# Statistics one step sooner, elu from h + 1, and the second attention's values as stationary column tiles

**Profiler page.** The page is one execution under the profiler, slowest core; times in us unless marked ns, Lnnn a source line. Parts: engine busy times, 40 slices in busy tenths (PEclk is TensorE's granted clock), DMA queues, the critical chain, the costliest instruction groups (busy, mean ns, idle before and its releaser), DMA issues. The chain is left out here.

```text
span 1494.7 us, 38546 instructions
## 1 busy us (share of the span) xinstructions
PE 1251.3 (84%) x10397; PEld 1168.4 (78%) x10450; DVE 1217.1 (81%) x4789; ACT 1040.4 (70%) x3702; POOL 859.9 (58%) x1034
## 2 busy tenths in 40 slices
PE   5888888722999999978999898888883199999998
PEld 4677677612999999976788788878872199999997
DVE  3788888844999999974778999999966199999997
ACT  4877777601666666655999999999971066666665
POOL 2247777767555555543344777777756355555554
PEclk9999999755999999996999999999975599999999
DMA  7401010151222222228000000000002322222221
GB/s 202 105 14 32 32 36 31 37 90 37 71 67 68 74 66 72 64 53 245 28 1 2 23 22 20 22 24 23 22 25 60 72 61 63 71 71 68 69 72 36
DMA packets 118592, 84.09 MB, mean 56 GB/s; under 512 B 23575, under 2 KB 109867, under 8 KB 118384
## 3 DMA queue, kind: packets, MB, share of 16 engines
q1 hardware_dynamic: 96240, 45.45, 12.4%
q0 software_dynamic: 18112, 34.27, 7.2%
q10 hardware_dynamic: 4032, 1.91, 0.9%
HBM read 43.44 MB, written 41.63 MB: 57 GB/s over the span
## 5 line engine op out<-in xcount | busy, mean ns | idle before, releaser
L868 ACT ACTIVATE hh<-bank,wst 128x128 f32<-128x128 f32 x1240 | 353.7, 368 | 186.1 <-PE bank L706 186.1
L706 PE MATMUL bank<-xsT,wst 128*128 128x128 f32 x2480 | 331.9, 277 | 0.0
L718 PE MATMUL bank<-experts,hh 128*128 x2480 | 328.9, 275 | 1.1 <-ACT hh L868 1.1
L456 POOL DMA_INDIRECT rows_by_pair<-X,idx_rows x256 | 256.4, 1002 | 99.2 <-issue 97.0
L706 PEld LDWEIGHTS bank<-xsT,wst 128*128 128x128 f32 x2480 | 305.5, 194 | 0.0
L718 PEld LDWEIGHTS bank<-experts,hh 128*128 128x128 f32 x2480 | 303.2, 193 | 1.5 <-issue 1.5
L774 ACT ACTIVATE ps<-es,negm 128x128 f32<-128x128 f32 x640 | 249.0, 403 | 7.6 <-DVE es L958 7.6
L478 POOL DMA_INDIRECT out_dram<-yo,xs x155 | 160.6, 1036 | 145.9 <-issue 78.9
L478 POOL DMA_INDIRECT between_blocks<-yo,xs x155 | 161.8, 1044 | 139.6 <-DVE yo L1275 73.8
L604 PE MATMUL bank<-hsb,pT 128*128 128x32 f32 (+1 forms) x1280 | 177.3, 285 | 0.8 <-ACT pT L784 0.8
L1252 DVE TENSOR_SCALAR xsn<-xs 128x128 f32<-128x128 f32 x310 | 110.2, 355 | 83.2 <-DMA xs<-rows_by_pair 64.7
(11 more groups left out here) (153 smaller groups left out, 2497.8 us busy)
## 6 DMA issues: line engine op xcount, KB each, us to landing
xs<-rows_by_pair SPq DMA_DIRECT2D x310, 66.5 KB
X<-in_x_dram SPq DMA_DIRECT2D x32, 256.0 KB, 3.8
X<-between_blocks SPq DMA_DIRECT2D x32, 256.0 KB, 3.9
experts<-in_L_ffn_W_dram SPq DMA_DIRECT2D x32, 128.0 KB, 2.5
rows_by_pair<-X,idx_rows POOLq DMA_INDIRECT x256, 2.4
between_blocks<-yo,xs POOLq DMA_INDIRECT x155
out_dram<-yo,xs POOLq DMA_INDIRECT x155
rows_by_pair<-no_row SPq DMA_DIRECT2D x29, 66.5 KB
```

Of the source, the lines that this page charges most:

```text
L456: pool.indirect_dma_start(rows_dram, bass.IndirectOffsetOnAxis(ap=idx_rows[l][:, n:n + 1], axis=0), X[:, n, :], None).then_inc(scattered, 16)
L706: mm = pe.matmul(HH_[k][:, c * P:(c + 1) * P], wst[k][:, c // 2, (c % 2) * P:(c % 2 + 1) * P], xsT[k % 2][:, :], start=True, stop=True)
L718: mm = pe.matmul(y, hh[k % 2][:, 2 * e + c, :], w2_c.rearrange("p a d -> p (a d)"), start=(c == 0), stop=(c == 1))
L868: ins = act.activation(hh[k % 2][:, c, :], HH_[k][:, c * P:(c + 1) * P], func, bias=wst[k][:, c // 2, HID + c % 2:HID + c % 2 + 1])
```

**Starting point.**

| | before |
|---|---|
| time, median of 3 runs | 1497.46 us (1493.42 to 1498.78) |
| the profiled execution's own time | 1496.5 us |
| its span | 1494.7 us |
| busy: TensorE | 1251.3 us (84%) |
| busy: VectorE | 1217.1 us (81%) |
| busy: ScalarE | 1040.4 us (70%) |
| busy: GpSimd | 859.9 us (58%) |
| mean granted TensorE clock | 0.919 |

**Computes.**

```python
x = x + gat(layernorm(x), adj, W, a)           # layer 0: one head; layer 1: four heads of 32
x = x + experts(layernorm(x), gate, W1, b1, W2, b2)   # 8 experts, the best two of each row

def gat(x, adj, W, a):                         # for each head
    h = x @ W
    e = leaky_relu((h @ a1)[:, :, None] + (h @ a2)[:, None, :], 0.2)
    p = softmax(where(adj > 0, e, -9e15))
    return elu(p @ h)                          # elu(v) = v if v > 0 else exp(v) - 1

def experts(x, ...):                           # sum over the two best experts
    return sum(weight_e * (act(x @ W1_e + b1_e) @ W2_e + b2_e))
    # layer 0: relu, and the two weights sum to 1; layer 1: gelu, softmax over all eight
```

**Change tried.**

- Both layers: the statistics of a group's rows, and what GpSimd makes of them, are done one step earlier (a step -1 is put ahead of the loop). ScalarE's scaling of the rows in layer 0 moves ahead of the copy of the second transposes; GpSimd's scaling in layer 1 moves ahead of the inverse deviations.
- Both layers: the copy of h out of PSUM adds 1, so that the weighted mean is h' + 1. Elu + 1 is then max(h' + 1, min(exp((h' + 1) - 1), 1)): one pass of ScalarE (the exponential) and one of VectorE. The negated minimum on ScalarE is gone. In layer 0 the 1 is taken away as the residual is added; in layer 1 it is left in, and 1 is taken off the second biases of layer 0 so that layer 1's rows come in smaller by 1.
- Layer 1: a head's values (128x32) are the stationary operand and its turned probabilities (128x128) move; the four heads write four groups of 32 rows of one PSUM bank. ScalarE copies the finished bank to SBUF, TensorE turns it back with four transposes in the next step, and VectorE weighs it from there.

```diff
-    MOMENTS = NQ + 5
+    MOMENTS = NQ + 6
...
+        minus_one = sb("minus_one", [P, 1])
...
+        oT = two("oT", [P, QG * P])
...
+            pool.memset(minus_one[:, :], -1.0)
...
             def deviations(l, t, lo, hi):
 
-                n = l * MOMENTS + t + 1
+                n = l * MOMENTS + t + 2
...
             def add_elu(q):
 
                 rows = X[:, QG * q:QG * q + QG, 0:P]
-                pool.wait_ge(elu_done, q + 1)
+                pool.wait_ge(elu_done, NQ + q + 1)
...
             for l in range(2):
-                for t in range(NQ + 11 + 2 * l):
-                    first, second = t < NQ, 0 <= t - 5 - l < NQ
+                for t in range(-1, NQ + 11 + 2 * l):
+                    first, second = t + 1 < NQ, 0 <= t - 5 - l < NQ
                     if l and second:
                         add_elu(t - 6)
                     if l and 0 <= t - 2 < NQ:
                         split_sums(t - 2)
+                    if l and 0 <= t < NQ:
+                        scale_rows(t, mv[(t - 1) % RQ][:, 0, :, :])
                     if first or second:
                         deviations(l, t, 0 if first else 1, 2 if second else 1)
-                    if first and l:
-                        scale_rows(t, mv[t % RQ][:, 0, :, :])
                     if second:
                         q = t - 5 - l
...
@@ -593,16 +597,30 @@
                     k = ph % 2 if l == 0 else u % 2
                     if u == 0:
                         pe.wait_ge(h_copied, G + 1)
-                        wait(pe, hp_done, G - 1)
+                        if l:
+                            wait(pe, oT_copied, q)
+                        else:
+                            wait(pe, hp_done, G - 1)
                     pe.wait_ge(pT_copied, n + 1)
                     for i in range(4):
                         p_i = pT[k][:, i * P:(i + 1) * P]
                         if l == 0:
                             c = slice(i * P, (i + 1) * P)
+                            mm = pe.matmul(O_[ph % 2][:, c], p_i, hsb[ph][:, c], start=True, stop=True)
                         else:
+                            rows = slice(i * hs, (i + 1) * hs)
                             c = slice(u * P + i * hs, u * P + (i + 1) * hs)
-                        mm = pe.matmul(O_[ph % 2][:, c], p_i, hsb[ph][:, c], start=True, stop=True)
+                            mm = pe.matmul(O_[0][rows, u * P:(u + 1) * P], hsb[ph][:, c], p_i, start=True, stop=True)
                     mm.then_inc(o_done, 1)
+
+                def turn_back(t, j):
+                    if not there(t, 5, NQ):
+                        return
+                    pe.wait_ge(hp_done, NQ + t - 5)
+                    pe.wait_ge(oT_copied, t - 4)
+                    for g in range(QG):
+                        mm = pe.transpose(O_[1][:, g * P:(g + 1) * P], oT[(j - 1) % 2][:, g * P:(g + 1) * P], ident[:, :])
+                    mm.then_inc(turned_back, 1)
...
@@ -661,6 +679,7 @@
                                 scores(t, j, u)
                             turn(t, j, u)
                             if u == 0:
+                                turn_back(t, j)
                                 transposes2(late[0])
                                 ranks(late[0])
...
                 def copy_h(t, j):
                     if there(t, 1, NQ):
                         act.wait_ge(h_done, l * NQ + t)
-                        act.activation(hsb[(j - 1) % 4][:, :], H_[:, :], ACT.Copy).then_inc(h_copied, 1)
+                        act.activation(hsb[(j - 1) % 4][:, :], H_[:, :], ACT.Copy, bias=1.0).then_inc(h_copied, 1)
...
-                def negated_min(t, j):
+                def copy_oT(t, j):
+                    if there(t, 4, NQ):
+                        act.wait_ge(o_done, NQ + (t - 3) * QG)
+                        act.activation(oT[j % 2][:, :], O_[0][:, :], ACT.Copy).then_inc(oT_copied, 1)
+
+                def exp_less(t, j):
 
                     if there(t, 4, NQ):
                         act.wait_ge(hp_done, l * NQ + t - 3)
-                        if l:
-                            act.wait_ge(resid_done, NQ + t - 5)
-                        act.activation(mn[j % 2][:, :], hp[j % 2][:, :], ACT.Relu, scale=-1.0).then_inc(mn_done, 1)
-
-                def exp_neg(t, j):
-                    if there(t, 4, NQ):
-                        act.wait_ge(mn_done, l * NQ + t - 3)
-                        act.activation(ex[j % 2][:, :], mn[j % 2][:, :], ACT.Exp, scale=-1.0).then_inc(ex_done, 1)
+                        act.activation(ex[j % 2][:, :], hp[j % 2][:, :], ACT.Exp,
+                                       bias=minus_one[:, :]).then_inc(ex_done, 1)
 
                 def scale_rows(t):
                     if l == 0 and there(t, 0, NQ):
                         act.wait_ge(rstd, t + 1)
                         for g in range(QG):
                             ins = act.activation(xn[t % 2][:, g, :], graph(t, g, 0, P), ACT.Identity,
-                                                 scale=mv[t % RQ][:, 0, g, 1:2])
+                                                 scale=mv[(t - 1) % RQ][:, 0, g, 1:2])
...
@@ -822,16 +840,17 @@
                         copy_xT(t, j)
                         rectify(t, j, 0)
                         exp_logits(t)
-                        negated_min(t, j)
-                        exp_neg(t, j)
+                        exp_less(t, j)
                         copy_h(t, j)
                         exps(t, j, 0)
+                        scale_rows(t)
                         copy_x2T(t)
-                        scale_rows(t)
                     else:
                         late = later(l, t, j, B)
                         for u in range(4):
                             rectify(t, j, u)
+                            if u == 3:
+                                copy_oT(t, j)
                             exps(t, j, u)
                             copy_pT(t, j, u)
                             if u == 0:
@@ -840,9 +859,8 @@
                                 copy_xT(t, j)
                                 exp_logits(late[0])
                             elif u == 2:
-                                negated_min(*late[0:2])
                                 copy_partsT(t, j)
-                                exp_neg(*late[0:2])
+                                exp_less(*late[0:2])
                             else:
                                 copy_sums(t, j)
                                 copy_h(t, j)
@@ -907,28 +925,28 @@
...
-                def row_stats(t, j, B, i):
-
-                    q = t - (5 + l) * i
+                def row_stats(t, i):
+
+                    q = t - (5 + l) if i else t + 1
                     if not 0 <= q < NQ:
                         return
                     if i == 0:
-                        dve.wait_ge(x_in[j], (B + (l * NB + 1)) * 16)
+                        dve.wait_ge(x_in[q % RQ], (q // RQ + (l * NB + 1)) * 16)
                     else:
                         dve.wait_ge(resid_done, l * NQ + q + 1)
                     for g in range(QG):
-                        ins = dve.bn_stats(st[j][:, i, g, :], graph(q, g, 0, P))
+                        ins = dve.bn_stats(st[t % RQ][:, i, g, :], graph(q, g, 0, P))
                     ins.then_inc(stats_done, 1)
 
-                def row_moments(t, j):
-
-                    lo, hi = 0 if there(t, 0, NQ) else 1, 2 if there(t, 5 + l, NQ) else 1
+                def row_moments(t):
+
+                    lo, hi = 0 if there(t, -1, NQ) else 1, 2 if there(t, 5 + l, NQ) else 1
                     if lo == hi:
                         return
-                    dve.wait_ge(stats_done, 2 * l * NQ + min(t + 1, NQ) + min(max(t - 4 - l, 0), NQ))
+                    dve.wait_ge(stats_done, 2 * l * NQ + min(t + 2, NQ) + min(max(t - 4 - l, 0), NQ))
                     for i in range(lo, hi):
                         for g in range(QG):
-                            ins = dve.bn_aggr(mv[j][:, i, g, :], st[j][:, i, g, :])
+                            ins = dve.bn_aggr(mv[t % RQ][:, i, g, :], st[t % RQ][:, i, g, :])
                     ins.then_inc(moments, 1)
...
                 def invert_sums(t, j):
                     if not there(t, 4, NQ):
                         return
-                    dve.wait_ge(o_done, t - 3 if l == 0 else NQ + (t - 3) * QG)
+                    dve.wait_ge(p_done, t - 3 if l == 0 else NQ + (t - 3) * QG)
                     dve.reciprocal(rinv[:, 0:QG * H], rowsum[j][:, 0:QG * H]).then_inc(rinv_done, 1)
 
                 def weigh(t, j):
@@ -970,45 +988,36 @@
                     G = l * NQ + t - 4
                     k = j % 2
                     dve.wait_ge(rinv_done, G + 1)
+                    dve.wait_ge(turned_back, t - 3) if l else dve.wait_ge(o_done, t - 3)
                     dve.tensor_tensor(hp[k][:, :].rearrange("p (b c) -> p b c", b=QG * H),
```

(59 more changed lines are left out.)

**Predicted.** After the change GpSimd was to bind the first attention; in the second ScalarE was busy 291 of 300 us. Sum: 1497 - 20 (first attention) - 4 (second) = 1473 us, range 1455 to 1490.

**Effect.** The edit cost 0.99% of the run time.

| | before | after |
|---|---|---|
| time, median | 1496.7 us (1493.4 to 1498.8, 4 runs) | 1511.1 us (1508.8 to 1512.5, 4 runs) |
| ratio to before | | 1.0099, 95% interval 1.0085 to 1.0114 |
| span of the profiled execution | 1494.7 us | 1510.4 us |
| first tile of layer 0's expert stage starts at | 352.3 us | 368.9 us |
| second attention: first exponential to first tile of its expert stage | 691.6 to 1188.3: 496.7 us | 707.7 to 1201.6: 493.9 us |

The kernel became 1% slower. The whole loss lies before the first expert stage: that stage starts 16.6 us later, and the end comes 15.7 us later.

A forecast was written before the change was run, and what follows sets the result against it.

The forecast's parts named there:

- 20 us from the first attention: First attention: 14 us over some 22 steps with scatters, and perhaps 6 us from the lighter steps before them.
- 4 us from the second: Second attention: ScalarE's idle 8.7 us stems from VectorE, whose 20.3 us exponential wait shrinks; 4 us credited over the stage.
- About 1.2 us of TensorE's 1.4 us wait per step should go: First attention: row scaling moved ahead of the copy, statistics one step earlier, so TensorE waits less for ScalarE.
- GpSimd as the next bound: First attention: GpSimd, 138 of 150 us busy or in issue gaps, then binds; step falls from 8.6 to about 7.9 us.
- The mixing was expected to take no longer than before: Second attention, TensorE: 92 us of 300; moves 128 columns instead of 32 but loads 32 instead of 128.
- The rival of the prediction: Second attention: mixing grows 4.6 us a step, TensorE binds at about 17 us instead of 13.3, near 1600 us; slower 0.10.

**Why the prediction was wrong.**

The prediction was 1473 us, 20 us from the first attention and 4 us from the second. The changed kernel took 1511.1 us: the first attention became 16.6 us longer and the second some 2 us shorter.

**The main cause.** The changed order lets TensorE idle twice in a row in every second step of the first attention, 1.98 us for the exponentials and 0.99 us for a copy, and with that its granted clock falls to half, for 3.4 and 6.8 us in turn. From 100 to 250 us the mean clock is 0.86 instead of 0.93. What shows it is a run of the changed kernel with nothing added but twelve useless transposes in the first of those idle times: the clock was 1.00 throughout that stretch, the work behind them began no sooner and no later within its step, and the kernel took 1479.8 us instead of 1511.1 us. The rows agree in size: 150 us at 0.86 instead of 1.00 is 21 us of TensorE's work lost, and 40 us at 0.92 ahead of it another 3 us; the first expert stage started 26.8 us earlier in that run. The low clock also accounts for the loss against the old kernel. Two steps took 17.4 us in the mean before and 18.7 us after. Where the clock is 1.00 they take 16.2 to 16.7 us in the old kernel and 16.5 us in the changed one with the transposes. So the low clock cost 0.7 to 1.2 us a pair before and 2.2 us after, and the order by itself neither gained nor lost anything that these rows can tell.

**The step that failed.** "About 1.2 us of TensorE's 1.4 us wait per step should go" took a wait as removed because its releaser was moved away. The row scaling's wait did go (24.2 to 0 us in 150 us), but TensorE only arrived earlier at the next thing that was late, the exponentials: their wait rose from 1.6 to 15.8 us and the copy's from 0 to 10.0 us, and the sum stayed 25.8 us. The exponentials wait for VectorE's leaky pass, and VectorE stands in its fixed list behind a wait for TensorE's logits of the step before: in one step of the changed kernel's trace it took them at 199.57 us and worked without a pause until its leaky pass began at 206.12 us, while TensorE ran dry at 206.6 us. So the steps form a loop through TensorE, VectorE and ScalarE that the scaling had not set; this is read from the waits of the trace. The trace of before showed that wait of VectorE, 19.4 us in the same 150 us; the prediction did not use it.

**What it left out.** The sum took TensorE's durations at the clock of before. A wait of about 1.5 us in each step had left the mean clock at 0.93; about the same total, gathered in every second step, brought it to 0.86.

**GpSimd as the next bound** (a step of 7.9 us): never reached as changed. With the clock held there were 73 scatters in 150 us, 8.2 us a step, with GpSimd busy 114.8 us and 24.6 us in issue gaps, 139 of 150 us. That is near the forecast, but GpSimd still waited 7.9 us there for VectorE's row moments, and TensorE still waited for the exponentials in every second step, so GpSimd is not shown to have set the pace. The first attention was then 10.2 us shorter than before, half of the 20 us forecast; by the figures above that gain came from the held clock and not from the wait that was taken away, so as far as it is near, it is luck.

**Elu's place and the row scaling's place.** With elu's pass put back ahead of the logits' wait the kernel took 1495.6 us, with the row scaling put back behind the copy 1496.5 us; the old kernel with two of VectorE's passes behind that wait, and nothing else changed, took 1496.5 us beside the old kernel's 1493.6 us. So the loss needs both. Elu's two passes behind that wait make the idle time 0.5 us longer (1.98 us against 1.49 us), and with the scaling ahead of the copy TensorE's waits are gathered in one step of two.

**The second attention** gained about half of the 4 us forecast. From the first exponential to the first expert tile it took 493.9 us, and 492.4 to 494.9 us in the three experiments with its new form, against 496.7, 494.3 and 494.7 us in the three profiles with the old form; about 2 us, not timed by itself. The 4 us were to come from ScalarE's idle time, which was to shrink with VectorE's wait for the exponential. That wait fell from 20.3 to 13.2 us, but ScalarE's idle time did not (8.7 and 8.8 us): the negation was traded for a copy, and ScalarE stayed at 291 of 300 us. Where the 2 us come from is not shown. The mixing was expected to take no longer than before; it fell from 92 to 39 us of 300, which bought little, as ScalarE binds there. The rival of the prediction, column tiles that lose their overlap and 1600 us, did not occur.

**What to carry to other kernels.**

Before crediting a wait that a change takes away, look for the wait that would be met next on the same engine: when an engine's waits per step do not fall (1.5 us before and 1.6 us after here), look for a loop through other engines that sets the pace. Where TensorE does most of the work, look at how its idle time is spread as well as at its sum, and read the granted clock of the stretch: two waits close together, 3 us in two steps, cost another 2.2 us here through the clock. To learn whether a loss is the clock or the order, put useless work into the idle time, where the engine really idles; if the kernel gets faster while the waits around that work stay as they were, it is the clock. And before calling the rest a gain of the order, compare both orders where both ran at full clock.

**What the runs showed of the hardware that was not expected.**

- At the same sum of TensorE's waits, 25.8 us in 150, the granted clock was 0.93 with waits of about 1.5 us in each step and 0.86 with 2.0 and 1.0 us in every second one. A single idle time of 1.50 us at 201.7 us of the old kernel's trace left the clock at 1.00, but in one of the same length from 192.5 to 194.0 us it fell to 0.50 for 3.4 us; the changed kernel's pairs of idle times brought a fall each time from 100 to 250 us.
- Twelve float32 transposes of the identity, 1.47 us in every second step, held the clock at 1.00 from 100 to 250 us, where it was 0.86 without them.
- With the new second attention every pass of ScalarE there is recorded longer: 468 instead of 404 ns for an exponential, 663 instead of 601 ns for the rectifying pass. The number of steps in 300 us is the same (90 rectifying passes in both), and so is the busy time (291.2 and 291.3 us). What stretches the records was not found.
